# A graph layer with a kernel mixer and routed experts: waits between the mixer's loops, its zero products, and the softmax tables between its blocks

## The chip, the core and the metric

The kernel runs on one core of a Trainium2 chip, as one program. What counts is the device time of one execution in microseconds. TensorE (PE) multiplies, VectorE (DVE) and ScalarE (ACT) work elementwise, GpSimd (POOL) here mostly issues gathers, and SyncE (SP) issues the other transfers.

## What is computed

The input is 3125 nodes of 256 numbers and 50000 edges, sorted by target. The layer adds three things to x: a hyperbolic graph attention, a mixer, and then a feed-forward layer with eight routed experts.

```python
xn = layernorm(x)
# graph attention: 4 heads, softmax over the edges of each target (and a self loop)
alpha = leaky_relu(s_i[dst] + s_j[src], 0.2)
a = exp(alpha - segment_max(alpha, dst)[dst])
out = segment_sum(xj[src] * (a / segment_sum(a, dst)[dst]), dst)
# mixer: 8 heads, attention by positive features over all nodes
phi(z) = exp(z @ proj.T - 0.5 * sum(z * z)) / sqrt(256) + 1e-6
kv = phi_k.T @ v;  attn = phi_q @ kv / (phi_q @ sum(phi_k))
out1 = layernorm(xn + attn @ Wo + bo);  mix = layernorm(out1 + relu(out1 @ W1 + b1) @ W2 + b2)
x = x + graph + mix
x = x + experts(layernorm(x))
```

## The kernel before

T = 25, the other counts follow: a node tile has R = 125 rows, P = 128, D = 256. The mixer's eight heads are done in four pairs g. `mixer_block(True)` (block A) does pairs 0 and 1, `mixer_block(False)` (block B) pairs 2 and 3. Beside the mixer, block A makes the scores of the edges: `edges` in A multiplies one-hot targets (OHT, made by VectorE from RBA, which SyncE loads tile by tile) with SIJ3, VectorE reduces the result into SD, and GpSimd gathers the sources' scores into SJ, 416 gathers. Both lie in the memory of GACC. Block B gathers the neighbours' features (G0B, G1B, four gathers a tile, two tiles ahead), VectorE scales them (RS) and TensorE and VectorE sum them into GACC through banks 6 and 7.

Between the blocks stands the stage of the tables (from L1300): TensorE transposes SJ and SD edge by edge into scores (`score`, L1333), VectorE makes running maxima per segment with scans, carries them across partitions (CRF, CRB, CI), combines them with two masks (HEAD, TAILS, L1445), ScalarE takes exponentials, and AT holds the result. SyncE loads pair 2's weights meanwhile. Each stage is a block with a barrier at its end.

For each pair a block runs, on every engine in its own program order:
- `setup(g)` (TensorE L874, ScalarE L1037, VectorE L1129): the weights' last row is subtracted (L1135, L1136), k and q are transposed (`turn`, L885) and multiplied by proj (L896), v is transposed, the bias goes through Wo (L906, bank 0, copied to BVWO at L1154), and v times Wo is made (L914, banks 2 and 3, copied to WVO at L1156). set_pe and set_v count these steps; SV is the number of VectorE's.
- the first loop (ph = 0): tile 0 clears banks 2 to 5 with products of zeros (L964), each tile makes its products with x in two banks (`products`, L955, needs xtm from ScalarE's `stage`, L1065, and xtl from VectorE's `tile_low`, L1168), squares and exponentials on ScalarE (L1085, L1095), and the sums for the keys one tile later.
- `finish_keys(g)` (TensorE L919, VectorE L1170): KVX, its transpose, its product with WVO (L931), and KVO (L1185, L1187; in block A also the halves KVH and KVL); `fin_v` counts them. `lows` makes the small halves of the queries' weights.
- the second loop (ph = 1): tile 0 makes only projections, from tile 1 on the attention products of the tile before (L1015) use KVO, and VectorE divides and adds into ACC (L1253 to L1260).

The loops are real loops of the hardware, two tiles a turn, with tile 0 and the last tiles written out. At the head of each tile of block A TensorE loads four tile numbers into registers (`steps_tiles`). SyncE in block A issues the transfers RBA one by one; behind pair 0's finish it issues the weights of pair 1 first. GpSimd clears GACC and Z at the head of block B (L834, L835).

## Time and profile before

| | us |
|---|---|
| time, median of 3 runs (2062.09 to 2064.52) | 2063.91 |
| the profiled execution, its own time | 2066.19 |
| its span, first to last instruction | 2064.6 |
| PE busy | 1711.9 (83%) |
| DVE busy | 1265.7 (61%) |
| POOL busy | 950.3 (46%) |
| ACT busy | 847.7 (41%) |

Block A begins near 172 us and ends near 779, the tables end near 840, block B near 1625; the rest is the mixer's own feed-forward, the expert layer and its routing. In the rows, a timeline line gives start, duration, engine, line, operation, result<-operands, count, and in brackets how long the engine had been idle and what it was released by. PEld is TensorE's weight load. "PEclk" is the granted clock as a share of 2.4 GHz.

### The profile page before, as it was taken

The numbers are of one execution on the slowest core, as the hardware profiler recorded it, in microseconds if no ns is written. First come the engines' busy times: TensorE is split into PE (matmuls) and PEld (weight loads), VectorE is DVE, ScalarE is ACT, GpSimd is POOL, SyncE is SP. The second block draws the span as 40 slices with busy tenths as digits, with TensorE's granted clock in tenths as the row PEclk, the third lists the DMA queues.
The fourth block names the chain that finished last, engine by engine and source line by source line (L and its number), as shares of the span: only waits on it lengthen the run. The fifth ranks groups of instructions, "written<-read, shape, count | busy, mean of one in ns | idle before, by whom it ended". The sixth has DMA issues, their size and how long they took to land. (4 is left out here: it accounts for less than half of the span.)

```text
span 2064.6 us, 35015 instructions
## 1 busy us (share of the span) xinstructions
PE 1711.9 (83%) x8845; PEld 1384.9 (67%) x8846; DVE 1265.7 (61%) x3257; ACT 847.7 (41%) x2367; POOL 950.3 (46%) x1061
## 2 busy tenths in 40 slices
PE   1803997998997997799999989998999794629996
PEld 0602675786776887588777777886666582628885
DVE  4685454554444556666667665666767798636775
ACT  1420563663664661333333422332333254625552
POOL 0205777777777700366645554775454200331222
PEclk9956998999998998799999999999999897559998
DMA  3074112111111101122232237226222360473420
GB/s 83 10 148 107 22 31 60 28 26 25 29 31 20 26 25 42 41 79 84 82 102 71 74 93 196 84 84 146 67 66 66 93 124 16 109 209 121 141 86 23
DMA packets 150897, 153.25 MB, mean 74 GB/s; under 512 B 72421, under 2 KB 124066, under 8 KB 150838
## 3 DMA queue, kind: packets, MB, share of 16 engines
q1 hardware_dynamic: 107396, 84.00, 15.6%
q0 software_dynamic: 41760, 67.94, 13.7%
q10 hardware_dynamic: 1684, 0.65, 0.1%
q8 instruction: 24, 0.39, 0.1%
q14 instruction: 33, 0.27, 0.0%
HBM read 123.35 MB, written 32.44 MB: 75 GB/s over the span
## 5 line engine op out<-in xcount | busy, mean ns | idle before, releaser
L843 POOL DMA_INDIRECT GACC<-sj_dram,idxT x416 | 413.4, 994 | 135.2 <-issue 135.2
L1205 DVE TENSOR_TENSOR GACC<-bank,GACC 125x265 f32 x416 | 179.7, 432 | 224.1 <-PE bank L947 133.2
L947 PE MATMUL bank<-RSB,PD 128*125 128x265 f32 x832 | 236.2, 402 | 24.5 <-DVE GACC L1205 24.3
L854 POOL DMA_INDIRECT G1B<-ft_dram,sidxB x208 | 212.8, 1023 | 88.4 <-issue 47.2
L854 POOL DMA_INDIRECT G0B<-ft_dram,sidxB x208 | 206.2, 991 | 94.1 <-issue 53.2
L947 PEld LDWEIGHTS bank<-RSB,PD 128*125 128x125 f32 x832 | 150.3, 190 | 85.5 <-DVE GACC L1205 58.6
L1085 ACT ACTIVATE WqTB<-bank 125x256 f32<-125x256 f32 x200 | 74.8, 379 | 237.5 <-PE bank L955 237.5
L1085 ACT ACTIVATE WqTA<-bank 125x256 f32<-125x256 f32 x200 | 74.9, 380 | 137.3 <-PE bank L955 135.2
L1219 DVE TENSOR_REDUCE GACC<-bank 128x96 f32 (+1 forms) x104 | 26.7, 257 | 167.8 <-PE bank L940 167.8
L1095 ACT ACTIVATE WqTB<-bank,nsqB 125x256 f32<-125x256 f32 x200 | 83.8, 470 | 93.3 <-PE bank L955 93.3
L1972 POOL DMA_INDIRECT out_dram<-O,ids x32 | 34.4, 1074 | 188.6 <-DVEq L2132 181.3
L1543 POOL DMA_INDIRECT buf_dram<-ROW,scidx x25 | 30.2, 1208 | 154.9 <-issue 140.8
L1015 PE MATMUL bank<-KVOB,WvTB 128*125 128x257 f32 x400 | 96.7, 384 | 0.0
L1004 PE MATMUL bank<-XN,WqTB 125*128 (+1 forms) x400 | 94.9, 380 | 0.0
L1095 ACT ACTIVATE WqTA<-bank,nsqA 125x256 f32<-125x256 f32 x200 | 84.1, 472 | 21.5 <-PE bank L955 17.7
L850 POOL COPY sidxB<-idxT 128x4 int32 x104 | 19.9, 191 | 152.1 <-DVE RSB L1236 151.9
L1074 ACT ACTIVATE WvTB<-bank 128x500 f32<-128x500 f32 x50 | 29.4, 588 | 141.2 <-PE bank L970 141.2
L1015 PEld LDWEIGHTS bank<-KVOB,WvTB 128*125 128x125 f32 x400 | 75.8, 190 | 13.0
L1004 PEld LDWEIGHTS bank<-XN,WqTB 125*128 125x128 f32 x400 | 75.7, 189 | 11.8
L955 PE MATMUL bank<-MHB,xtmB 128*125 128x512 f32 x200 | 83.4, 498 | 0.0
L955 PE MATMUL bank<-WHB,xtmB 128*125 128x512 f32 x200 | 76.3, 463 | 3.7 <-DVE KVOB L1187 3.7
L955 PE MATMUL bank<-WHA,xtmA 128*125 128x512 f32 x200 | 69.9, 431 | 11.4 <-issue 11.4
(536 smaller groups left out, 4813.3 us busy)
## 6 DMA issues: line engine op xcount, KB each, us to landing
RBA<-rel_dram SPq DMA_DIRECT2D x104, 125.0 KB
buf_dram<-ZB SPq DMA_DIRECT2D x32, 257.0 KB, 8.4
W1e<-in_L_ffn_w_dram SPq DMA_DIRECT2D x8, 1024.0 KB, 7.1
W2e<-in_L_ffn_w_dram SPq DMA_DIRECT2D x8, 1024.0 KB, 11.0
GACC<-sj_dram,idxT POOLq DMA_INDIRECT x416
BR<-buf_dram POOLq DMA_DIRECT2D x8, 516.0 KB, 7.0
BE<-buf_dram SPq DMA_DIRECT2D x8, 512.0 KB, 4.4
G0B<-ft_dram,sidxB POOLq DMA_INDIRECT x208, 2.8
```

What stands on the lines that cost most here:

```text
L843: pool.indirect_dma_start(out=SJ[:, u, :], out_offset=None, in_=sj_dram, in_offset=bass.IndirectOffsetOnAxis(ap=idxT[:, u:u + 1], axis=0)) ...
L854: pool.indirect_dma_start(out=G[par][:, k, :], out_offset=None, in_=ft_dram, in_offset=bass.IndirectOffsetOnAxis(ap=sidx[:, par, k:k + 1], ...
L947: pe.matmul(bank[6 + k % 2][0:R, 0:265], OH[:, par, k, :], RS[:, par, k, :], start=True, stop=True).then_inc(o_full, 1)
L955: last = pe.matmul(to[0:R, :], one_pass(x_[:, par, k, :]), one_pass(w_[:, k, :]), start=(n + k == 0), stop=(n + k == 3))
L1004: last = pe.matmul(to, EB[:, 1 - par, cols], row(XN, t - 1), stop=last_(t), **kw)
L1015: last = pe.matmul(bank[3 + h][0:R, 0:D + 2 if first else D + 1], p_[:, 2 * h + mb, :], k_[:, 2 * h + mb, :], start=(n == 0), stop=(n == 2 ...
L1074: act.activation(PT[:], bank[2][:, 0:4 * R].rearrange("p (b r) -> p b r", b=4), ACT.Copy, scale=1.0 / 16, bias=EPS_ATT).then_inc(phi_full, 1)
L1085: last = act.activation(EB[:, par, h * D:(h + 1) * D], bank[0][0:R, h * D:(h + 1) * D], ACT.Square, scale=SCALE * 0.5 ** 0.5, accum_out=sq ...
L1095: last = act.activation(EB[:, par, h * D:(h + 1) * D], bank[1][0:R, h * D:(h + 1) * D], ACT.Exp, bias=nsq[:, par, h:h + 1])
L1205: v.tensor_tensor(acc, bank[6 + k % 2][0:R, 0:265], acc, ALU.add).then_inc(o_used, 1)
L1543: pool.indirect_dma_start(out=buf_dram, out_offset=bass.IndirectOffsetOnAxis(ap=sidx[:, t:t + 1], axis=0), in_=ROW[:, t, :], in_offset=Non ...
L1972: pool.indirect_dma_start(out=out, out_offset=bass.IndirectOffsetOnAxis(ap=ids[:, par, j:j + 1], axis=0), in_=O[:, par, j, :], in_offset=N ...
```

## The change

1. SD's layout becomes head by head (edges of one head next to each other), and ScalarE copies SJ head by head to SS at the start of the tables; the scores read these.
2. BVWO goes to another memory (LAST["k"]) and has its own step of set_v (SV = 7). At the end of setup TensorE waits for that step alone; the wait for WVO stands ahead of the zero products, which move behind tile 0's other products and are done in one pass.
3. VectorE's `tile_low` of tile 0 moves into setup and into `finish_keys`; ScalarE's wait at the end of its setup goes.
4. The wait for fin_v at the end of TensorE's `finish_keys` moves into the tiles of the second loop, from tile 1 on.
5. The subtraction of the last row (`without_last`) moves, for the second pair of a block, into the last tile of the first pair; the wait for att_used moves behind the transposes of k.
6. In the tables the second mask's part of the combination is made by ScalarE into M, and VectorE takes one maximum over all heads. ScalarE then clears GACC, which GpSimd did at the head of block B.

```diff
@@ -653,7 +653,7 @@
 SJ = flat[:, 0:SB * P * GH].rearrange("p (s h) -> p s h", h=GH)
-SD = flat[:, SB * P * GH:3 * SB * P * GH].rearrange("p (s h) -> p s h", h=2 * GH)
+SD = flat[:, SB * P * GH:3 * SB * P * GH].rearrange("p (h s) -> p h s", h=2 * GH)
@@ -712,7 +712,7 @@
         spare = WTs["v"][:].rearrange("p c d -> p (c d)")
-        BVWO = spare[:, 0:PW]
+        BVWO = LAST["k"][:]
@@ -761,7 +761,7 @@
-        SV, SA, SPE = 6, 2, 7
+        SV, SA, SPE = 7, 2, 7
@@ -831,7 +831,6 @@
             else:
-                pool.memset(GACC[:], 0.0).then_inc(p_ready, 1)
@@ -839,7 +838,7 @@
                     if u == 64:
-                        pool.memset(SD[:, STEPS:, :], 0.0)
+                        pool.memset(SD[:, :, STEPS:], 0.0)
@@ -875,7 +874,6 @@
                 pe.wait_ge(e_full, done(2 * g * T - 1))
-                pe.wait_ge(att_used, done(g * T - 1))
@@ -886,6 +884,7 @@
                 turn("k", 0, set_v, SV * g + 1)
+                pe.wait_ge(att_used, done(g * T - 1))
@@ -914,6 +913,7 @@
@@ -931,7 +931,6 @@
                 last.then_inc(fin_pe, 1)
-                pe.wait_ge(fin_v, 1 + 3 * g + 3)
@@ -959,11 +958,10 @@
                     regs = steps_tiles(mybir.EngineType.PE, u) if first else None
-                    if ph == 0 and zero(t):
-                        for b in range(4):
-                            pe.matmul(bank[2 + b][:, 0:D + 2], zr[:], zw[:], start=True, stop=False, skip_group_check=True)
...
+
+                        pe.wait_ge(fin_v, 1 + 3 * g + 3)
@@ -988,6 +986,11 @@
                         edges(ue, 2, 4, regs)
+                    if ph == 0 and zero(t):
+
+                        pe.wait_ge(set_v, SV * (g + 1))
+                        for b in range(4):
+                            pe.matmul(bank[2 + b][:, 0:D + 2], one_pass(zr[:]), one_pass(zw[:]), start=True, stop=False, skip_group_check=True)
@@ -1050,7 +1053,6 @@
                 last.then_inc(set_a, 1)
-                act.wait_ge(set_pe, SPE * g + 7)
@@ -1126,15 +1128,19 @@
-            def setup(g):
-                c(v.tensor_copy(bcp[:], bc[:, 4 * g:4 * g + 4]))
-                c(v.tensor_copy(BVB, bcp[:].unsqueeze(2).to_broadcast([P, 4, P])))
+            def without_last(g):
...
+
+            def setup(g):
+                if g == g0:
+                    without_last(g)
+                c(v.tensor_copy(bcp[:], bc[:, 4 * g:4 * g + 4]))
+                c(v.tensor_copy(BVB, bcp[:].unsqueeze(2).to_broadcast([P, 4, P])))
@@ -1150,8 +1156,10 @@
                 last.then_inc(set_v, 1)
+                tile_low(0, 0, 2 * g * T)
+                v.wait_ge(set_pe, SPE * g + 6)
+                v.tensor_copy(BVWO, bank[0][:]).then_inc(set_v, 1)
                 v.wait_ge(set_pe, SPE * g + 7)
-                v.tensor_copy(BVWO, bank[0][:])
@@ -1180,6 +1188,7 @@
                 lows(g)
+                tile_low(0, 0, (2 * g + 1) * T)
@@ -1206,8 +1215,8 @@
                 def tile(t, par, B, Q, u):
-                    if zero(t):
-                        tile_low(t, par, B)
+                    if ph == 1 and g == g0 and last_(t):
+                        without_last(g + 1)
@@ -1216,7 +1225,7 @@
-                        v.tensor_reduce(SD[:, bass.ds(4 * u, 4), :], bank[6][:, 0:96].rearrange("p (k s c) -> p k c s", s=3, c=2 * GH),
+                        v.tensor_reduce(SD[:, :, bass.ds(4 * u, 4)].rearrange("p c k -> p k c"), bank[6][:, 0:96].rearrange("p (k s c) -> p k c s", s=3, c=2 * GH),
@@ -1312,6 +1321,7 @@
     FI = sb("FI", [P, SB * P], ctx=ctx)
+    zero = sb("zero", [P, 1], ctx=ctx)
@@ -1333,8 +1343,8 @@
-        source = lambda h: lambda b: SJ[:, b * P:(b + 1) * P, h]
-        target = lambda k: lambda b: SD[:, b * P:(b + 1) * P, k]
+        source = lambda h: lambda b: SS[:, h, b * P:(b + 1) * P]
+        target = lambda k: lambda b: SD[:, k, b * P:(b + 1) * P]
@@ -1343,6 +1353,7 @@
         for h in range(GH):
+            pe.wait_ge(ev_a, h + 1)
@@ -1356,7 +1367,7 @@
         last.then_inc(tr, 1)
-        pe.wait_ge(ev_a, 6)
+        pe.wait_ge(ev_a, 10)
@@ -1375,6 +1386,9 @@
+
+        for h in range(GH):
+            act.activation(SS[:, h, :], SJ[:, :, h], ACT.Copy).then_inc(ev_a, 1)
@@ -1385,6 +1399,13 @@
+
+        act.wait_ge(ev_v, 5)
+        for h in range(GH):
+            for b in range(SB):
+                last = act.activation(M[:, h, b * P:(b + 1) * P], TAILS[:, b, :], ACT.Identity, bias=CI[:, 1, b, h:h + 1])
+        last.then_inc(ev_a, 1)
+        act.activation(GACC[:].rearrange("p t c -> p (t c)"), zero[:].to_broadcast([P, T * 265]), ACT.Copy).then_inc(p_ready, 1)
@@ -1411,11 +1432,12 @@
         c(v.tensor_copy(D0L[:, 0:SB * P], d0))
+        v.memset(zero[:], 0.0)
...
         for h in range(GH):
-            c(leaky(XS, h, bank[h][:], h + 1))
+            c(leaky(XS, h, bank[h][:], GH + h + 1))
@@ -1428,22 +1450,24 @@
         v.tensor_copy(TRB[:], bank[1][0:GH, :])
-        v.wait_ge(ev_a, 5)
+        v.wait_ge(ev_a, 9)
...
         for h in range(GH):
-            last = leaky(SS, h, bank[(6, 7, 4, 5)[h]][:], 7 + h)
+            last = leaky(SS, h, bank[(6, 7, 4, 5)[h]][:], 11 + h)
...
         v.wait_ge(tr, 12)
-        c(v.tensor_copy(CI[:].rearrange("p k b h -> p (k b h)"), bank[2][:, 0:2 * SB * GH]))
-        for k, mask in enumerate((HEAD, TAILS)):
-            for h in range(GH):
-                for b in range(SB):
-                    own = M2[:, h, b * P:(b + 1) * P]
-                    last = v.scalar_tensor_tensor(out=own, in0=mask[:, b, :], scalar=CI[:, k, b, h:h + 1], in1=own, op0=ALU.add, op1=ALU.max)
-            c(last)
+        v.tensor_copy(CI[:].rearrange("p k b h -> p (k b h)"), bank[2][:, 0:2 * SB * GH]).then_inc(ev_v, 1)
+        v.wait_ge(ev_v, 5)
+        for h in range(GH):
+            for b in range(SB):
+                own = M2[:, h, b * P:(b + 1) * P]
+                last = v.scalar_tensor_tensor(out=own, in0=HEAD[:, b, :], scalar=CI[:, 0, b, h:h + 1], in1=own, op0=ALU.add, op1=ALU.max)
+        c(last)
+        v.wait_ge(ev_a, 15)
+        c(v.tensor_tensor(M2[:], M2[:], M[:], ALU.max))
```

## Rows read from the trace of the kernel before

**Rows 1.** Windows: busy us of each engine, granted clock; block B's first loop.

```profile
868.00:1035.00 167.00, 163.10 (x714) 134.06 (x714) 104.70 (x285) 57.62 (x202) 106.24 (x130) 0.98 0.28 80
```

**Rows 2.** Timeline of TensorE at the end of setup, pairs 0 and 1.

```profile
210.53 3.80 PE L964 MATMUL bank<-zw,zr 1*128 1x258 f32 x8 [3.72 <-issue]
214.25 1.22 PE L955 MATMUL bank<-WHA,xtmA 128*125 128x512 f32 x2
...
509.06 2.34 PE L964 MATMUL bank<-zw,zr 1*128 1x258 f32 x8 [3.50 <-issue]
511.33 1.22 PE L955 MATMUL bank<-WHA,xtmA 128*125 128x512 f32 x2
```

**Rows 3.** Timeline of TensorE at the end of setup, pair 2.

```profile
866.87 2.00 PE L964 MATMUL bank<-zw,zr 1*128 1x258 f32 x8 [1.98 <-DVE WoSB L1156]
868.80 1.08 PE L955 MATMUL bank<-WHB,xtmB 128*125 128x512 f32 x2
```

**Rows 4.** Timeline behind the finish of pairs 0, 1 and 2.

```profile
358.90 0.35 DVE L1197 TENSOR_SCALAR OHTA<-RBA,iota_p 125x512 bf16<-125x512 bf16 x1 [5.42 <-DMA RBA<-rel_dram]
359.64 1.22 PE L955 MATMUL bank<-WHA,xtlA 128*125 128x512 f32 x2 [3.90 <-DVE xtlA L1168]
...
646.65 1.19 PE L955 MATMUL bank<-WHA,xtmA 128*125 128x512 f32 x2 [5.45 <-issue]
...
1042.33 0.73 PE L955 MATMUL bank<-WHB,xtmB 128*125 128x512 f32 x2 [1.83 <-DVE KVOB L1187]
```

**Rows 5.** Windows behind the setups of pairs 0, 1, 2 and a finish.

```profile
214.20:220.00 5.80, 5.80 (x18) 3.92 (x17) 0.00 (x0) 1.34 (x6) 4.28 (x5) 0.50 0.07 2
511.30:516.00 4.70, 4.70 (x13) 3.38 (x13) 0.00 (x0) 1.34 (x6) 3.48 (x5) 0.50 0.06 1
646.60:650.40 3.80, 3.75 (x10) 2.72 (x11) 0.00 (x0) 0.82 (x4) 2.88 (x4) 0.50 0.07 2
869.20:872.20 3.00, 3.00 (x8) 2.30 (x7) 0.00 (x0) 0.58 (x3) 1.78 (x3) 0.50 0.09 19
```

**Rows 6.** Timeline at the head of pair 1's setup.

```profile
482.68 0.73 DVE L1214 TENSOR_TENSOR PTLA<-WvTA,PTHA 128x500 fp32r<-128x500 f32 x1 [0.43 <-ACT PTHA L1078]
...
488.65 1.07 PE L885 MATMUL bank<-ident,S0A 128*128 128x128 f32 x8 [3.41 <-DVE S0A L1136]
...
489.02 0.74 DVE L1136 SCALAR_TENSOR_TENSOR S1A<-lastqA,lessA,S1A 128x512 f32<-128x512 f32 x1
```

**Rows 7.** Tables: weight loads by tile (ns min/median/max), then the timeline.

```profile
L1333 PEld LDWEIGHTS bank<-ident,GACC x128: 308/335/338, 779.9 to 815.9; 128*128 128x128 f32 x128
...
L1342 PEld LDWEIGHTS bank<-ident,FI x4: 132/140/142, 799.4 to 799.9; 128*128 128x128 f32 x3, 32*128 32x128 f32 x1
...
799.22 0.60 ACT L1376 ACTIVATE XS<-bank 128x512 f32<-128x512 f32 x1 [4.06 <-PE bank L1333]
...
818.06 4.29 DVE L1445 SCALAR_TENSOR_TENSOR M<-HEAD,CI,M 128x128 f32<-128x128 f32 x16
...
828.16 0.63 ACT L1390 ACTIVATE XS<-XS 128x512 f32<-128x512 f32 x1 [11.09 <-DVE XS L1449]
```

**Rows 8.** Timeline at the head of block B.

```profile
840.02 5.62 POOL L834 MEMSET GACC<- 128x6625 f32 x1 [118.41 <-POOLq L1300]
...
840.25 5.87 DVE L1130 COPY bcpB<-bcB 128x4 f32<-128x4 f32 x1
...
848.07 1.06 ACT L1040 ACTIVATE WHB<-early 128x1024 fp32r<-128x1024 f32 x1 [9.38 <-DVE early L1136]
...
848.12 3.65 PE L885 MATMUL bank<-ident,early 128*128 128x128 f32 x16 [9.30 <-DVE early L1136]
```

**Rows 9.** Waits in block B's first loop: who for whom, us, times, longest.

```profile
POOL sidxB L850 <- DVE RSB L1236: 26.4, 25, 11.2
```

**Rows 10.** GpSimd's index copies by tile, second loops of pairs 2 and 3.

```profile
L850 POOL COPY sidxB<-idxT x21: 183/183/186, 1069.4 to 1211.6; 128x4 int32 x21
...
L850 POOL COPY sidxB<-idxT x19: 183/183/185, 1464.5 to 1606.1; 128x4 int32 x19
```

## Prediction

> **What bounds the kernel now.** I read the page's busy shares and slices first, then the stages in windows, then the timeline around each point that the change touches. The windows show that inside the mixer's loops TensorE is busy nearly all the time: 163.1 of 167 us in the first loop of block B [rows 1]. So the loops are bound by TensorE, and a microsecond by which TensorE enters a loop earlier is a microsecond off the end, as long as nothing else holds the loop. What is left is between the loops, where TensorE stands, and in the softmax tables between the two blocks. GpSimd's gathers don't hold block B: in its first loop GpSimd waited 26.4 us for VectorE's r_full, 25 times [rows 9].
>
> There are two blocks (A: pairs 0 and 1, B: pairs 2 and 3), so four setups and four finishes, and one table stage.
>
> **1. The end of each setup.** Before, TensorE waits for set_v = 6 at the end of setup, which VectorE gives only after three copies that start when the last products end; then come the zero products, then the first products of tile 0. The idle ahead of the zero products and their own length are in [rows 2] and [rows 3]. Pair 0: products start at 214.25, and the last products of setup ended at 210.53 - 3.72 = 206.81: 7.4 us. Pair 1: 511.33 - (509.06 - 3.50) = 5.8 us. Pair 2: 868.80 - (866.87 - 1.98) = 3.9 us; pair 3 repeats pair 2 with 3.9. After the change TensorE needs only BVWO, copied while the last products run, and xtl, which ScalarE and VectorE now make during the last products. Block A has one thing more in this gap: TensorE loads four tile numbers into registers, about 1.6 us of "issue". Within the loops the same loads vanish behind queued products, so I charge half of it, 0.8 us (bounds 0 and 1.6). Starts: 6.6 + 5.0 + 3.9 + 3.9 = 19.4 us (17.8 to 21.0).
>
> The zero products don't vanish, they move behind tile 0's second products. Eight records took 3.80 us at the low clock and 2.00 at the high one [rows 2, 3], 0.25 us a record at the high clock. In one pass there are four records, each at most as long as before, so at most 1.0 us at the high clock; I take half of it, 0.5 us, as for one pass in the place of two. In tile 1 TensorE waits for the exponentials anyway, so most of it is hidden: I charge 0.3 each, 1.2 us in all (bounds 0 and 4). Their wait for set_v = 7, behind which all of tile 1 is queued, is over by then: VectorE's copies end 2 us after the products of setup. xtl, now ahead of these copies in VectorE's queue, waits for ScalarE's xtm, which follows ScalarE's last copy of setup and is ready before.
>
> **2. The end of each finish.** TensorE waits for fin_v (KVO ready) before tile 0, which doesn't need it. Idle before tile 0: 5.45 us for pair 1 and 1.83 for pair 2 [rows 4]; pair 3 repeats pair 2 with 1.83. In block A the register load is again in it, minus 0.8. The wait moves to tile 1, ahead of its transposes and products; VectorE had KVO ready about 4 us after the products of finish, and tile 0 takes 3 us at the high and 5 at the low clock, so at worst 1 us comes back in pair 1. Sum: 4.65 + 1.8 + 1.8 = 8.3 us (6.5 to 9.1). **Pair 0 gives nothing**: its tile 1 waits for the transfer RBA, which SyncE issues behind the weights of pair 1, and these wait for KVO. VectorE sat 5.42 us until 358.90 for it and TensorE restarted at 359.64 [rows 4]; KVO comes when it did, so TensorE only waits longer there. The moved wait is also met in every tile of the second loops. [...] I charge 1 us in all (0 to 5 for 100 tiles).
>
> **3. The clock after each gap.** After each of these gaps the granted clock fell to its lower level, 1.2 GHz, for a while: 5.8 us in pair 0, 4.7 in pair 1 and 3.8 after its finish, 3.0 in pair 2 [rows 5], and in block B three more such stretches (after the finish of pair 2, after the setup and the finish of pair 3). With these at 2.7 to 3.0 us each the stretches make 26 us, and at twice the clock the work in them takes half: 13 us. What came before each fall was a stand of 2 to 5.6 us, and this stand is what the change removes. Finishes keep other stands (for KVX and KVXT), so some falls will remain. I take 9 us (0 to 13).
>
> **4. The k products of pairs 1 and 3.** VectorE's four subtractions of the last row (0.74 us the last of them, 2.6 in all) stood ahead of the transposes of k: TensorE sat 3.41 us [rows 6]. They move to the head of the last tile, on VectorE still. They stand there ahead of PTLA, for which TensorE waits, and VectorE had only 0.43 us free there [rows 6]. So in pair 1 the last attention products come 2.2 us later, and then the transposes start at once, but their copies wait for VectorE, which has the same work as before less the gap. I get 0.65 us for pair 1 and, the same way with a gap of 1.2 us ahead of the sums, 1.2 for pair 3: 1.9 us (0 to 3). The wait for att_used now lets k through and holds only q. ScalarE's copy WH comes from the same source and has slack.
>
> **5. The tables.** TensorE's weight loads of SJ and SD are strided (16 and 32 bytes between elements): 335 ns each, against 140 for the contiguous FI [rows 7], and as they overlap by a tenth, 0.255 against 0.12 us apart. A head has 16 of them and 8 of the penalty at 0.16, which gives 4.66 us a head, and ScalarE indeed waited 4.06 us between copies of 0.60 [rows 7]. Contiguous, a head takes 3.1 us, and VectorE's two scans and maximum (3.2 us a head) bind instead. ScalarE's first copy to SS delays the start by 0.6, and the first two blocks ran at the low clock, where the load is no shorter. VectorE then starts head 3 at 795.1, not 799.9: 4.8. The 32 loads for SS heads 0 and 1 shrink from 7.7 to 3.7 us and those for heads 2 and 3 too; VectorE then sets the time: masks to 801.2, the carries' copies and scans 3.6 us, four maxima 2.6, CI 0.2. CI is ready near 807.6 against 818.0: 10.4 us. From there two sets of 16 operations of 4.29 us each ran one behind the other on VectorE [rows 7]. Now one set goes to ScalarE. The nearest pair of biased activations stands 0.37 us apart at 256 elements; with 0.84 ns an element (0.63 us at 512 [rows 7], 1.06 at 1024 [rows 8]) 128 elements take 0.26, 4.2 us in all. VectorE's new wait for them has the first exponential behind it. A maximum over 2048 elements follows (about 2.3 us; four maxima of 512, at 0.69 as in [rows 6], would be 2.8). VectorE gains 2.0. But ScalarE then clears GACC, 6625 elements, about 5.8 us by the same slope, and its exponentials stand behind it: CI to first exponential was 10.1 us (828.16 - 818.06) and becomes 10.5. The rest of the chain, ScalarE bound, keeps its length. Sum: 10.4 - 0.4, less 0.3 for a head start of the clock that may fall in the new idle: **9.7 us** (2 to 11.5).
>
> By the Trainium skill (ScalarE: Activation LUTs, What ACT_TABLE_LOAD costs) an operation with a pointer bias is about 280 ns and 0.833 ns an element, and neighbours overlap by 93 ns; estimated from that page, the 16 masks take 4.7 us, and the sum for the tables would be 9.2.
>
> **6. The start of block B.** GpSimd cleared GACC in 5.62 us, and beside it VectorE's copy of 128x4 took 5.87 us [rows 8] where the same line takes 0.16 to 0.18 for the other pairs: it was held. TensorE started k at 848.12 after 9.30 us [rows 8]. Now nothing of that size runs on GpSimd (Z's 0.53 stays), and the subtractions of k (1.4 us) come first: start at 1.7 us into the block against 8.1. **6.4 us** (5.8 to 6.6).
>
> **Sum.** 19.4 + 8.3 - 1.2 - 1.0 + 9 + 1.9 + 9.7 + 6.4 = 52.5 us. The profiled execution took 2066.2 us (span 2064.6 and 1.6 around it): 2013.7. The median of the runs is 2.3 lower than that execution: **2011**. With all bounds good 2000, with all bad about 2038.
>
> **The rivals.**
> Clock stays: the falls remain since the stands inside finish and the tables remain. For it: a fall followed even a stand of 2 us. Against: each fall follows the very stands removed. Term 3 is gone: 2020.
> Tables give nothing: the strided loads aren't what costs, or their gain ends behind ScalarE's clearing. Then +0.6 for the copies and +0.4 for ScalarE: term 5 is -1, 2022. Against: 335 against 140 ns.
> Gathers bind: TensorE enters block B's loops 4 us earlier, but VectorE's RS for the first tile comes only 1 us earlier in pair 2. GpSimd had only about 1 us a tile free (26.4 over 25 [rows 9]). If up to 3 us come back at both setups: 2017.
> Some moved wait is still the last one (xtl, BVWO, WVO), so that the starts gain half: 14 less, 2025.
> Slower: the loops of B have no fixed pace. Tiles of the second loop take 7.11 us in pair 2 and 7.87 in pair 3 (first and last start of 21 and 19 tiles) [rows 10], with TensorE and VectorE handing banks 6 and 7 to each other. If the earlier entry puts the other 78 tiles a further 0.76 us apart, 59 us are lost: 2070. It decides from 0.67 us a tile. Against: only 0.43 of the 0.76 is new work in pair 3, the order within a tile is unchanged.
>
> **How the numbers follow.** Forecast 0.60 (2003 to 2019 alone), clock stays 0.14, half the starts 0.08, tables give nothing 0.07, gathers bind 0.06, slower 0.03, no change 0.02. Range 2000 to 2032: it takes in the rivals but the last two and pairs of them. A measurement of this kernel can tell about 0.2% (4 us). Faster 0.95, same 0.02, slower 0.03.
>
> **What would show it.** Products of tile 0 within 2 us of setup's last products in four places; zero products in four records each, behind tile 0; granted clock above 0.9 in these stretches; pair 0's tile 1 still waiting for RBA; loads from SS and SD near 140 ns; first exponential right behind a 6 us operation on ScalarE; no long copy at B's start. A pace of B's tiles other than 6.3, 7.1 and 7.9 us would make the prediction wrong.

## The result and the profile after

| | before | after |
|---|---|---|
| median of 4 runs, us | 2064.22 | 2002.82 (1999.56 to 2008.62) |
| ratio | | 0.9695 (95%: 0.9676 to 0.9714) |
| the profiled execution, its own time and span | 2066.19, 2064.6 | 2008.62, 2007.0 |

61.4 us less by the medians and 57.6 by the profiles, where 52.5 were predicted (2011 us). The profiled execution of after is the slowest of its four: at a mean granted clock of 0.917 it spans 2007.0 us, the others 1997.9, 2001.2 and 2001.1 at 0.921 to 0.922. So two traces of the same kernel can lie 9 us apart, and below I go by stages. A stand below is a stretch in which an engine waits.

The first loop of block B, the windows view with the columns of [rows 1]: the loop is as full as it was (163.10 of 167 us again), and from tile 0's first products to the finish it takes 162.1 us, 162.8 before, so what is gained ahead of it is kept. The four others are the stretches behind the three setups and pair 1's finish, as in [rows 5]: the granted clock, 0.50 before, is 1.00.

```profile
823.00:990.00 167.00, 163.10 (x721) 134.16 (x720) 108.23 (x291) 57.72 (x202) 107.91 (x130) 0.99 0.28 81
205.50:211.00 5.50, 5.50 (x29) 3.89 (x27) 2.13 (x5) 3.41 (x9) 4.00 (x5) 1.00 0.06 5
497.50:503.00 5.50, 5.50 (x29) 3.91 (x28) 2.67 (x6) 2.82 (x9) 4.16 (x5) 1.00 0.08 10
621.60:626.00 4.40, 3.39 (x18) 2.36 (x19) 4.26 (x10) 2.19 (x8) 2.94 (x2) 1.00 0.02 0
823.20:826.20 3.00, 3.00 (x14) 2.21 (x12) 2.60 (x7) 1.16 (x6) 0.00 (x0) 1.00 0.00 0
```

The timeline of after around the moved waits (start, duration, engine, line, operation, count, idle before and its releaser). Rows without a bracket follow their predecessor at once.

```profile
205.54 0.82 PE L954 MATMUL bank<-WHA,xtmA 128*125 128x512 f32 x2
208.83 0.74 PE L993 MATMUL bank<-zw,zr 1*128 1x258 f32 x4
...
326.95 6.68 PE L931 MATMUL bank<-WoSA,WkTA 128*128 128x256 f32 x16 [1.38 <-DVE WkTA L1188]
349.93 0.35 DVE L1206 TENSOR_SCALAR OHTA<-RBA,iota_p 125x512 bf16<-125x512 bf16 x1 [12.36 <-DMA RBA<-rel_dram]
350.66 1.21 PE L954 MATMUL bank<-WHA,xtlA 128*125 128x512 f32 x2 [11.42 <-DVE xtlA L1176]
...
478.40 0.55 PE L1018 MATMUL bank<-KVHA,PTHA 128*125 128x258 f32 x1 [4.05 <-DVE PTLA L1223]
481.11 1.91 PE L883 MATMUL bank<-ident,S0A 128*128 128x128 f32 x8
497.53 0.81 PE L954 MATMUL bank<-WHA,xtmA 128*125 128x512 f32 x2
621.58 0.71 PE L954 MATMUL bank<-WHA,xtmA 128*125 128x512 f32 x2 [0.17 <-issue]
823.21 0.82 PE L954 MATMUL bank<-WHB,xtmB 128*125 128x512 f32 x2
1193.38 0.85 PE L954 MATMUL bank<-WHB,xtmB 128*125 128x512 f32 x2
```

Against [rows 2 to 4]: tile 0's first products stood at 214.25, 511.33 and 868.80 and behind the finish of pair 1 at 646.65. No "issue" idle is left ahead of them, 0.17 at the most: the register loads run while products are queued. Two waits have grown: RBA at pair 0's finish is now 11.42 us of TensorE (3.90 before), and PTLA in the last tile 4.05 (2.10 before).

The tables and the head of block B, against [rows 7] and [rows 8]: first weight loads by tile (ns min/median/max), then the timeline.

```profile
L1343 PEld LDWEIGHTS bank<-ident,GACC x96: 186/192/338, 754.7 to 778.2; 128*128 128x128 f32 x96
L1343 PEld LDWEIGHTS bank<-ident,SS x32: 192/192/338, 754.3 to 767.0; 128*128 128x128 f32 x32
```

```profile
753.14 4.14 ACT L1391 ACTIVATE SS<-GACC 128x512 f32<-128x512 f32 x4 [5.03 <-PEq L694]
762.50 0.60 ACT L1387 ACTIVATE XS<-bank 128x512 f32<-128x512 f32 x1 [2.08 <-PE bank L1343]
765.18 0.60 ACT L1387 ACTIVATE XS<-bank 128x512 f32<-128x512 f32 x1 [2.08 <-PE bank L1343]
782.39 0.19 DVE L1462 COPY CI<-bank 128x32 f32<-128x32 f32 x1
782.62 4.78 ACT L1406 ACTIVATE M<-TAILS,CI 128x128 f32<-128x128 f32 x16 [3.44 <-DVE CI L1462]
787.30 5.71 ACT L1408 ACTIVATE GACC<-zero 128x6625 f32<-128x6625 f32 x1
787.50 2.29 DVE L1470 TENSOR_TENSOR M<-M 128x2048 f32<-128x2048 f32 x1 [0.59 <-ACT M L1406]
792.91 0.61 ACT L1411 ACTIVATE XS<-XS 128x512 f32<-128x512 f32 x1
...
804.75 0.53 POOL L834 MEMSET ZB<- 128x514 f32 x1 [84.67 <-POOLq L1309]
806.48 3.65 PE L883 MATMUL bank<-ident,early 128*128 128x128 f32 x16 [2.93 <-DVE early L1136]
807.52 0.25 DVE L1142 COPY bcpB<-bcB 128x4 f32<-128x4 f32 x1
```

TensorE now makes a head in 2.68 us (4.66 before), VectorE binds with 3.24. The loads of 338 ns are those at the head of the stage, at the low clock. The first exponential comes right behind the clearing, and the copy that had taken 5.87 us takes 0.25.

Where the 57.6 us came from, as the difference in start of the same work in both traces (column 2), and what the prediction's terms give for the same stretch (its 9 us for the clock shared out by the lengths in [rows 5]):

| stretch | measured | predicted |
|---|---|---|
| setup and first loop, pair 0 | 11.1 | 8.3 |
| finish and second loop, pair 0 | -4.0 | -0.2 |
| k products, pair 1 | 0.6 | 0.65 |
| rest of setup, first loop, pair 1 | 8.5 | 6.3 |
| finish and second loop, pair 1 | 10.55 | 5.7 |
| tables | 8.55 | 9.7 |
| start of block B | 6.0 | 6.4 |
| setup, pair 2 | 4.9 | 4.6 |
| finish and second loop, pair 2 | 4.5 | 2.55 |
| k products, pair 3 | 2.0 | 1.2 |
| setup, pair 3 | 5.1 | 4.6 |
| first loop, pair 3 | -4.25 | 0 |
| finish, pair 3 | 4.55 | 2.55 |
| what follows | -0.5 | 0 |

### The profile page after: what moved, and what is told of

Read it like the earlier page. It is cut to its first block and busy times, and to the rows that moved or that the text cites. A ratio compares the mean times of both kernels' runs of the same rounds, so it can differ in the third digit from the quotient of the medians.

```text
span 2007.0 us, 35007 instructions
## 1 busy us (share of the span) xinstructions
PE 1673.9 (83%) x8829; PEld 1355.6 (68%) x8830; DVE 1259.7 (63%) x3243; ACT 862.3 (43%) x2388; POOL 933.8 (47%) x1060
## 5 line engine op out<-in xcount | busy, mean ns | idle before, releaser
L853 POOL DMA_INDIRECT G1B<-ft_dram,sidxB x208 | 208.4, 1002 | 88.4 <-issue 47.5
L853 POOL DMA_INDIRECT G0B<-ft_dram,sidxB x208 | 200.9, 966 | 94.1 <-issue 53.2
L1018 PEld LDWEIGHTS bank<-KVOB,WvTB 128*125 128x125 f32 x400 | 76.3, 191 | 13.4
L2051 PE MATMUL bank<-W2l,Hh 128*128 128x256 f32 (+1 forms) x256 | 75.1, 294 | 0.0
```

Source lines behind the costliest of these rows:

```text
L853: pool.indirect_dma_start(out=G[par][:, k, :], out_offset=None, in_=ft_dram, in_offset=bass.IndirectOffsetOnAxis(ap=sidx[:, par, k:k + 1], ...
L1018: last = pe.matmul(bank[3 + h][0:R, 0:D + 2 if first else D + 1], p_[:, 2 * h + mb, :], k_[:, 2 * h + mb, :], start=(n == 0), stop=(n == 2 ...
L2051: last = pe.matmul(bank[6 + j % 2][0:m, 0:D], one_pass(h_[:, f, j * P:j * P + m]), one_pass(w_[:, par, f, :]), start=(n == 0), stop=(n == ...
```

## The experiments

All start from the changed kernel. Each group ran on one chip, beside its own runs of before (2066.93, 2065.36 and 2064.12 us for a, b and c). The changed kernel itself was not run again beside them, so a difference of a few us between two medians says little, and where intervals overlap the traces have to decide.

| run | median us | ratio to before (95%) |
|---|---|---|
| changed kernel | 2002.82 | 0.9695 (0.9676 to 0.9714) |
| a1 clearing on GpSimd | 2007.05 | 0.9725 (0.9691 to 0.9760) |
| a2 setup waits for all | 2018.49 | 0.9781 (0.9745 to 0.9816) |
| a3 the same, filled | 2014.55 | 0.9761 (0.9731 to 0.9791) |
| a4 finish waits | 2013.44 | 0.9744 (0.9710 to 0.9777) |
| b1 RBA first | 1989.44 | 0.9626 (0.9605 to 0.9648) |
| b2 last row later | 2002.09 | 0.9698 (0.9677 to 0.9719) |
| b3 clearing paced | 1997.36 | 0.9682 (0.9649 to 0.9715) |
| b4 finish filled | 2001.34 | 0.9691 (0.9673 to 0.9709) |
| c1 SJ strided | 2005.43 | 0.9728 (0.9702 to 0.9753) |
| c2 last row in setup | 2008.32 | 0.9734 (0.9715 to 0.9752) |
| c3 masks on VectorE | 1998.62 | 0.9686 (0.9669 to 0.9703) |
| c4 together | 1978.78 | 0.9590 (0.9572 to 0.9607) |

**a1.** GACC is cleared by GpSimd again.

```diff
+                        pool.memset(GACC[:], 0.0).then_inc(p_ready, 1)
                         pool.memset(Z[:], 0.0).then_inc(p_ready, 1)
...
-                act.activation(GACC[:].rearrange("p t c -> p (t c)"), zero[:].to_broadcast([P, T * 265]), ACT.Copy).then_inc(p_ready, 1)
```

> Changed kernel with one part undone: GpSimd clears GACC at the head of block B again, ScalarE no longer does it ahead of the exponentials. The changed kernel took 2002.8 us. My theory (part 6): VectorE's ops at the head of the block are held beside the 5.6 us clearing, so the k products of pair 2 start 6.4 us later after the block's start (about 8.1 us in instead of 1.7); ScalarE's first exponential comes up to 1.7 us earlier, since it no longer stands behind the clearing. Net +4.7 us: 2007.5. Rival: only the 128x4 copy was ever held, and as the subtractions of the last row now stand ahead of it, they run at once and the k products start on time: -1.7 us, 2001.

+4.2 us by the medians. Its timeline:

```profile
800.59 5.62 POOL L834 MEMSET GACC<- 128x6625 f32 x1 [77.45 <-POOLq L1310]
802.32 3.47 PE L884 MATMUL bank<-ident,early 128*128 128x128 f32 x16 [2.93 <-DVE early L1137]
802.69 0.75 DVE L1137 SCALAR_TENSOR_TENSOR early<-lastqB,lessB,early 128x512 f32<-128x512 f32 x1
803.36 3.34 DVE L1143 COPY bcpB<-bcB 128x4 f32<-128x4 f32 x1
```

By the medians that is the size of my theory (4.7), but the intervals of a1 and of the changed kernel overlap, and the way is another. The k transposes start on time (1.69 us into the block, 1.68 in after), and the subtraction beside the clearing takes its usual 0.75. Only the 128x4 copy is held, until the clearing ends (806.2), and with it the copies of k behind it: the k products start 7.91 us into the block instead of 5.12. By the last products of setup the delay is 4.1, less the 1.6 by which the first exponential comes earlier (8.89 us behind CI instead of 10.52): 2.5 by the traces. So with the subtractions ahead of the copy, the clearing still costs 2.8 to 4.1 of the 6.4 us of part 6, and the new order alone gains the rest. In before's order the copy stood ahead of the subtractions of k for 5.87 us, so there the clearing by itself would be worth about 5.6 (an estimate from this row and the 0.25 of after; no run has it).

**a2, a3.** TensorE waits for all copies at the end of setup; a3 fills that wait in block A.

```diff
+                        if first:                     # a3 alone
+                            for _ in range(14):
+                                pe.matmul(bank[7][:, 0:P], ident[:], ident[:], start=True, stop=True)
-                        pe.wait_ge(set_v, SV * g + 6)
+                        pe.wait_ge(set_v, SV * g + 7)
```

> Changed kernel, but TensorE waits at the end of each setup for all of VectorE's copies (WVO too) as before; the zero products stay behind tile 0. My theory (terms 1 and 3): four stands of about 2 us come back (two copies of 0.65 us and the signals; the first copy and xtl now run earlier), 8 us, and after each the granted clock falls to 0.5 for 3 to 5 us, which costs 1.5 to 2.5 us each: +14 to +18 in all, about 2018. Rival (the clock does not depend on a stand this short): stands alone, +8, about 2011.

> As the kernel before it (TensorE waits for all copies at the end of each setup), but in block A TensorE makes 14 products of ident by ident into an unused bank during the wait, about 2 us of work at the high clock. Nobody reads them. If the stand brings the clock down (my theory of term 3), tile 0 of pairs 0 and 1 now runs at the high clock (0.31 us a bf16 product instead of 0.6) and the kernel is 3 to 5 us faster than the one without them. If the clock falls for another reason, or not at all, it is as fast as that one or up to 1 us slower.

(The products with WH are of fp32r and not bf16, see [rows 8].)

+15.7 us for a2 by the medians, 3.9 less for a3. Tile 0's first products and what stood ahead of them, pairs 0, 1 and 2 of a2, then pair 1 of a3:

```profile
210.93 0.71 PE L954 MATMUL bank<-WHA,xtmA 128*125 128x512 f32 x2 [3.26 <-issue]
...
506.18 1.04 PE L954 MATMUL bank<-WHA,xtmA 128*125 128x512 f32 x2 [3.01 <-issue]
507.03 1.05 PE L954 MATMUL bank<-WLA,xtmA 128*125 128x512 f32 x2
...
831.40 0.73 PE L954 MATMUL bank<-WHB,xtmB 128*125 128x512 f32 x2 [1.38 <-DVE WoSB L1164]
```

```profile
497.54 3.29 PE L919 MATMUL bank<-ident 128*128 128x128 f32 x28
500.71 0.70 PE L957 MATMUL bank<-WHA,xtmA 128*125 128x512 f32 x2
501.25 0.64 PE L957 MATMUL bank<-WLA,xtmA 128*125 128x512 f32 x2
```

A stand costs its length: from setup's last products to the end of the first loop a2 loses 3.5 us in pair 0, 4.9 in pair 1 and 1.65 in pair 2, and 1.6 up to the zero products in pair 3, 11.7 in all. (Pair 3's first loop then gave 3.5 back: 164.5 us from its zero products against 167.9 in after; b3 is about this loop.) The register load is the larger half of the 3.0 to 3.3 in block A: in block B the stand is 1.38. The clock fell after one of the four (granted 0.52 from 506.2 to 509.2 us), and there 1.5 us of the 4.9 were its own: with the same wait filled, pair 1's stretch is 1.55 shorter. That is one execution against one, and a stand of 3.26 us had not brought the clock down in pair 0; the medians of a2 and a3 lie 3.9 us apart, but their intervals overlap. So it is not shown that filling keeps the clock up. My theory's size is confirmed for the stands; of its falls there was one instead of four, and the rest of the medians' 15.7 is not explained by these traces.

**a4.** The wait for KVO stands at the end of finish again.

```diff
                         last.then_inc(fin_pe, 1)
+                        pe.wait_ge(fin_v, 1 + 3 * g + 3)
...
-                                pe.wait_ge(fin_v, 1 + 3 * g + 3)
```

> Changed kernel, but the wait for KVO stands again at the end of each finish, ahead of tile 0, as before. My theory (term 2): nothing for pair 0 (its tile 1 waits for the transfer RBA either way), 3.7 us for pair 1, 1.8 each for pairs 2 and 3, so +7.3, and with a low clock after the stand of pair 1 and perhaps the others another 2 to 4: +10, about 2013. Rival: tile 1 waits anyway (for the exponentials and KVO), so that half of it was hidden: +4, 2007.

+10.6 us. For pair 1 the idle ahead of tile 0 is 5.47 us again, and finish and second loop are 6.65 longer; for pairs 2 and 3 the idle is 1.83 us each: 10.3. (Pair 2's stretch up to the next setup is only 0.3 longer, since its finish products took 3.72 us here and 5.41 in after.) For pair 0 nothing (154.2 us from finish's products to the next setup in after, 153.9 here). The load of registers is in the 5.47, so it is not 3.7. With the wait out of the tiles, a tile of block A's second loops takes 5.058 and 5.018 us here (starts of the one-hot targets, 18 tiles each), with it 5.061 and 5.018 in after: the wait that tiles now meet costs nothing, where I charged 1 us in all.

**b1.** SyncE's order at pair 0's finish.

```diff
-                            targets(2 * HB * (g - g0) + 1, HB)
+                            targets(2 * HB * (g - g0) + 1, HB + 1 if g == g0 else HB)
                         if g == g0:
                             sp.wait_ge(fin_v, 1 + 3 * (g + 1))
-                            weights(g + 1)
+                            load_weights(sp, WS, LAST, WoS, g + 1, lambda i: targets(HB + 2 + i, 1))
```

(in block A; `load_weights` calls its last argument with 0 to 4 between its transfers, and the targets that follow start 6 later).

> Changed kernel (2002.8 us), with SyncE's order at pair 0's finish mended: the transfer RBA for tile 1 of the second loop goes out before SyncE waits for KVO and issues pair 1's weights, and one RBA transfer goes out between each two of the weight transfers. My theory (the part of term 2 that was costed at nothing for pair 0): TensorE's stand of 11.4 us in tile 1 is SyncE's order alone. It goes, and the low clock after it (5 us at half speed, 2.5 us): -10 to -13, about 1991. Rival: RBA lands late behind the 512 KB weight transfers whoever is issued first, so that two or three tiles wait 2 to 3 us each: -4 to -6, about 1998.

-13.4 us. The stand of 11.42 is gone, TensorE waits 1.16 for KVLA:

```profile
333.93 0.81 PE L962 MATMUL bank<-WHA,xtmA 128*125 128x512 f32 x2
338.42 0.64 PE L976 MATMUL bank<-ident,WqTA 125*128 125x125 f32 x4 [1.16 <-DVE KVLA L1208]
```

From finish's products to pair 1's k transposes it takes 139.4 us, against 154.2 in after and 149 to 151 in eight of the other runs. These have to be compared like with like: with finish's products at the low clock, as here (6.43 us for the 16), the stretch takes 153.4 to 154.2 us in after, a2 and a4, which makes 14 to 15 us; with them at the high clock (3.72 us) it takes 149.6 to 150.7 in seven runs with the old order and 136.4 in c4, which makes 13 to 14. My theory stands: it was the order of one queue.

**b2, c2.** VectorE's subtractions of the last row, in two other places.

```diff
-                            if ph == 1 and g == g0 and last_(t):   # b2: to behind PTL, and in block B behind sums(u - 1, regs, 0, 2)
-                                without_last(g + 1)                # c2: to the head of setup(g)
```

> Changed kernel, with VectorE's four subtractions of the last row in the last tile of pairs 0 and 2 behind what TensorE waits for there (behind PTL in block A, behind the first two sums in block B) instead of ahead of it. The changed kernel shows TensorE standing 4.05 us for PTL in pair 1's setup and 3.28 us for GACC ahead of pair 3's. My theory (term 4, 1.9 us predicted, with a cost in it that was avoidable): -2 in pair 1 and -1 in pair 3, about 2000. Rival: VectorE has the same work up to the copies of k, for which TensorE waits next, so the stand only moves behind the k transposes: 0 to -0.5.

> Changed kernel, but VectorE's subtractions of the last row of pairs 1 and 3 stand in the setup again, ahead of the copies of k, as before. Theory (term 4 as predicted): +1.9 us (0.65 in pair 1, 1.2 in pair 3). Rival, after the run with the subtractions moved later in the last tile made no difference: VectorE's work is the bound between the last tile and the copies of k wherever they stand, and the move was worth 0 to 0.5 us. In the trace: TensorE stands 3.4 us ahead of the k transposes again, and about 4 us less ahead of the last tile's last products.

b2 is at -0.7 us, no difference. TensorE's stand for PTLA falls from 4.05 to 2.04 us (before had 2.10), and stands of 1.50 and 0.80 appear behind it:

```profile
474.88 0.35 PE L1018 MATMUL bank<-KVHA,PTHA 128*125 128x258 f32 x1 [2.04 <-DVE PTLA L1221]
...
478.93 1.09 PE L883 MATMUL bank<-ident,S1A 128*128 128x128 f32 x8 [1.50 <-DVE ACC L1271]
480.81 3.72 PE L895 MATMUL bank<-projT,WkTA 128*128 128x256 f32 x16 [0.80 <-DVE WkTA L1146]
```

VectorE's work binds there, wherever it stands. c2 is at +5.5 by the medians; its trace shows +2.0 ahead of pair 3's k transposes and nothing against after in pair 1, so term 4 is shown in pair 3 (2.0 for 1.2). Pair 1 is not resolved: from the last but one tile's ACC to setup's last products c2 takes 19.5 us and the runs with the new order 18.6 to 19.6, by the clock they had there. What the medians have beyond 2.1 us stays open; this execution had a clock of 0.917, as the profiled one of after.

**b3.** The 32 transfers that clear buf_dram go out one by one.

```diff
                             for k in range(XE * SLOT // P):
+                                if k > 0:
+                                    sp.wait_ge(z_out, 16 * k)
                                 sp.dma_start(buf_dram[k * P:(k + 1) * P, :], Z[:]).then_inc(z_out, 16)
```

> Changed kernel, with SyncE's 32 transfers that clear buf_dram (257 KB each), at the start of pair 3's first loop, issued one after the landing of the other instead of all at once. The changed kernel shows VectorE waiting 4.0 us in tile 1 of that loop for the gathered rows G0B while the DMA engines are over 90% busy, and before's 1.3 us. My theory (what became of the gain between pair 3's setup and its finish, 4 us in the traces): the gathers queue behind these transfers. Then the wait falls below 1 us and the loop is 2.5 to 4 us shorter: about 1999.5. Rival: the gathers are late because GpSimd issues them late (it waits for r_full of the tile before), then nothing changes: 2003; the worst case is that the loads behind the paced transfers land later than the end of the first loop, which nobody waits for.

-5.5 us by the medians (0.9682, whose interval overlaps that of after). The traces decide. GpSimd's last issue for tile 1 of pair 3, VectorE's wait there and the transfers of that stretch (count, KB each, median us from issue to landing), after:

```profile
1203.84 1.04 POOL L853 DMA_INDIRECT G0B<-ft_dram,sidxB  x1 [0.30 <-issue]
1212.97 0.68 DVE L1241 TENSOR_TENSOR PD<-iota_f,relT 128x500 f32<-128x500 f32 x1 [3.99 <-DMA G0B<-ft_dram,sidxB]
1216.38 0.73 PE L954 MATMUL bank<-WHB,xtlB 128*125 128x512 f32 x2 [3.24 <-DVE xtlB L1176]
...
buf_dram<-ZB SPq DMA_DIRECT2D x17, 257.0 KB, 13.3
```

and before, from 1250 to 1282 us, then b3, from 1190 to 1222:

```profile
buf_dram<-ZB SPq DMA_DIRECT2D x6, 257.0 KB, 13.5
G0B<-ft_dram,sidxB POOLq DMA_INDIRECT x8, 4.9
...
buf_dram<-ZB SPq DMA_DIRECT2D x10, 257.0 KB, 2.9
G0B<-ft_dram,sidxB POOLq DMA_INDIRECT x8, 3.3
```

The gathers were issued 9 us before their rows were there, so the rival (a late issue) is out: they stood in the DMA engines beside 257 KB writes that took 13.3 us to land. Paced, these take 2.9, the gathers 3.3 (4.9 in before), VectorE no longer waits, and the loop takes 162.3 us from its zero products to finish's products, against 167.9 in after, 164.4 to 165.0 in seven of the other unpaced runs and 166.0 to 166.8 in three. VectorE's wait is between 0.56 and 3.99 us in all eleven traces of changed kernels without pacing, and absent in the two with it (b3 and c4). This is the place where pair 3's first loop lost its 4.25 us. About 2.6 of it are there against most runs; the rest came with a low clock behind the stand of 3.24 us (granted 0.59 from 1216.4 to 1220.0 us in after).

**b4.** Both stands inside finish are filled in block A.

```diff
+                        if first:
+                            for _ in range(6):
+                                pe.matmul(bank[7][:, 0:P], ident[:], ident[:], start=True, stop=True)
                         pe.wait_ge(fin_v, 1 + 3 * g + 1)    # and the same ahead of the wait for + 2
```

> Changed kernel, with 6 products of ident by ident into an unused bank (1.4 us at the high clock, nobody reads them) in each of the two stands inside the finishes of pairs 0 and 1 (1.51 us for KVX and 1.38 us for its transpose). In the traces of one and the same code there the 16 products of finish took 3.72 us in some executions and 6.68 in others. Theory A (the stands bring the clock down): with the stands filled they take 3.72 both times, tile 0 too, and the kernel is 1.5 to 3 us faster. Theory B (where the clock falls depends on something else, such as when the loop ends): it stays a matter of chance and the time is the same or 0.5 us worse.

-1.5 us by the medians, within the interval; the four runs lie within 1.3 us (2000.83 to 2002.10), those of after within 9. Finish's products run at the high clock in both pairs, and again in c4: four of four with the stands filled, against 12 of 24 in block A's finishes without. That speaks for theory A, but half the unfilled ones ran high too, so four of four can be chance (1 in 16), and the gain in time is not told from the noise.

**c1.** The scores' sources are read from SJ, 16 bytes apart.

```diff
-                source = lambda h: lambda b: SS[:, h, b * P:(b + 1) * P]
+                source = lambda h: lambda b: SJ[:, b * P:(b + 1) * P, h]
```

> Changed kernel (2002.8 us), but TensorE loads the source scores from SJ again, with 16 bytes between elements, for the 16 loads of 4 heads each (SD stays contiguous; ScalarE's copies to SS stay too). By the 335 ns loads of the kernel before, which were of both strides: SJ's loads are back near 0.25 us apart instead of 0.12, so 8 of a head's loads are slow, a head takes about 3.9 us on TensorE instead of 3.1, above VectorE's 3.23: 0.5 to 0.7 us a head, +2 to +3 us in the stage and in all. 
ScalarE's copies show the pace of a head:

```profile
759.50 0.60 ACT L1387 ACTIVATE XS<-bank 128x512 f32<-128x512 f32 x1 [3.04 <-PE bank L1343]
763.14 0.60 ACT L1387 ACTIVATE XS<-bank 128x512 f32<-128x512 f32 x1 [3.04 <-PE bank L1343]
```

3.64 us a head instead of 2.68, for 8 strided loads of 24. TensorE binds again, CI comes 29.99 us into the stage instead of 28.33 (in the runs whose stage began at the high clock, as this one): +1.7, and +2.6 by the medians, whose intervals overlap.
**c3.** Both sets of masks on VectorE, none on ScalarE.

```diff
-                for h in range(GH):        # ScalarE
-                    for b in range(SB):
-                        last = act.activation(M[:, h, b * P:(b + 1) * P], TAILS[:, b, :], ACT.Identity, bias=CI[:, 1, b, h:h + 1])
...
+                for k, mask in enumerate((HEAD, TAILS)):        # VectorE, as before
-                c(v.tensor_tensor(M2[:], M2[:], M[:], ALU.max))
```

> Changed kernel, but both sets of 16 mask operations run on VectorE again (two times 4.3 us), without ScalarE's 16 and the maximum over 2048 elements; ScalarE still clears GACC, now as soon as it is through with SS. From CI to the first exponential the changed kernel took 10.5 us (4.9 masks beside ScalarE's, 2.3 maximum, 1.4 more; the exponential stood 1.7 behind the clearing). Theory: the split itself gains 2 us and the clearing behind it eats 1.7; without the split the clearing is hidden and the chain is that of before, 10.1 us: -0.4 to 0, about 2002.6. Rival: the chain through VectorE sets the rest of the stage (its subtractions feed all four exponentials), so the split gains at its end what it loses at its head: +2, 2004.8.

1998.6 us, not to be told from after. CI to the first exponential is 10.33 us (10.52 in after), and from there to GpSimd's first instruction of block B it is 11.84 in both. The split of the masks brings nothing as long as the clearing stands behind it.

**c4.** b1, b3 and b4, and ScalarE's clearing in two halves, the first in its 3.44 us of idle time ahead of the masks.

```diff
+                act.activation(gflat[:, 3312:], zero[:].to_broadcast([P, T * 265 - 3312]), ACT.Copy)
                 act.wait_ge(ev_v, 5)
...
-                act.activation(GACC[:].rearrange("p t c -> p (t c)"), zero[:].to_broadcast([P, T * 265]), ACT.Copy).then_inc(p_ready, 1)
+                act.activation(gflat[:, 0:3312], zero[:].to_broadcast([P, 3312]), ACT.Copy).then_inc(p_ready, 1)
```

> A version meant to beat both: the changed kernel with RBA's transfers put between the weights' (13.4 us in a run alone), the clearing of buf_dram paced (5.4 by medians, 2.6 by the loop's length against the other runs), the two stands in block A's finishes filled (1.5 by medians), and ScalarE's clearing of GACC in two halves, the first in its idle 3.4 us ahead of the masks, the second behind them, so that the first exponential no longer stands behind it (1.7). If these are independent: 2002.8 - 13.4 - 2.6 - 1.5 - 1.7 = 1983.6 us, down to 1981 with the medians' value for the pacing. If the gain of the first gives the finish of pair 0 what the filling would have given: 1985.

1978.8 us, 24 below the changed kernel and 85 below before; the sum of the parts was 1983.6, or 1981 with the medians' value for the pacing. The exponential no longer waits for the clearing (8.89 us behind CI, 1.6 less):

```profile
770.59 2.95 ACT L1426 ACTIVATE GACC<-zero 128x3312 f32<-128x3312 f32 x1
774.57 0.63 ACT L1429 ACTIVATE XS<-XS 128x512 f32<-128x512 f32 x1 [1.03 <-DVE XS L1491]
```

## Why the prediction held, and where it did not

The time lay in the range, 8 us below the forecast and at the edge of the forecast's own case (2003 to 2019). Part of that closeness is luck: stage by stage in the table above the prediction was 15.4 us too low in some places and 10.2 too high in others, and these misses largely cancel. Point by point:

- **The end of each setup (19.4).** 22.4 by tile 0's first products. a2 gives back 10.4 of it there, so the share of the wait is shown; the other 12.0, the zero products that stood ahead of tile 0 (10.1 us in the four places) and copies that start earlier, is read from the traces alone. Mis-sized was the register load: charged at half, 0.8 us in each of two places, it is hidden whole, since products are queued ahead of it; that is 1.6 of the miss of 3.0. The zero products take 0.74 us now, and what of it counts (I charged 0.3) no run isolates. Pair 0 also gained 0.9 us ahead of setup's last products, 0.65 of it as VectorE's small copies of the bias now stand behind the subtractions; I had not seen that.
- **The end of each finish (8.3).** Right for pairs 2 and 3 (1.83 each, a4). Pair 1 gave 6.65 and not 4.65: the register load again, and the clock. The 1 us that I charged for the moved wait in all tiles is shown by no run: with it or without it a tile takes the same time to 0.003 us (a4).
- **Pair 0's finish "gives nothing".** The named cause is right (RBA behind the weights, a4 and b1), but it cost 4.0 us: about 3.0 because finish's products ran at the low clock (6.68 us for 16 instead of 3.72), the rest behind a stand that had grown from 3.90 to 11.42. In the runs of the same order whose finish products were at the high clock the stretch takes 149.6 to 150.7 us, before's 150.6, so "nothing" is right there. I had written that TensorE only waits longer there, and not asked whether the stand could be had: 13.4 us lay in that order.
- **The clock (9).** The sign is right and in this trace the size was low. The stretches of [rows 5] run at 1.00; behind setups and pair 1's finish they gave 2.4, 2.4, 0.6, 0.8 and 1.65, and pair 1's finish products another 2.7, where before's were low (6.42 us instead of 3.72). With 0.9 for pair 1's transposes of KVX and about 2.3 for each finish of pairs 2 and 3, less the 3.0 of pair 0's finish, that is some 13 us. But the place of a fall is not fixed by the code (below), so no sum of single stretches is exact to better than some 5 us. The rival "clock stays" is refuted: no trace of a changed kernel but a2's has a fall behind a setup of block A, where before has two. That a stand alone brings the clock down is not shown: three of a2's four left it up.
- **k products (1.9).** 0.6 in pair 1 and 2.0 in pair 3, where I had 0.65 and 1.2. c2 shows pair 3's and does not resolve pair 1's.
- **Tables (9.7).** 8.5, and 9.4 where the stage begins at the high clock. The loads are what cost (c1). The loads took 192 ns and not the 140 of FI, but one starts every 0.11 us, so a head takes 2.68 us instead of my 3.1. Mis-sized: ScalarE's four copies to SS took 4.14 us instead of 2.4, and the heads' start at the low clock lasted longer, so the last scan came 2.9 us earlier instead of 4.8. ScalarE's 16 masks took 4.78 us (I took 4.2; the estimate from the Trainium skill, ScalarE: Activation LUTs, What ACT_TABLE_LOAD costs, was 4.7). From the copy of CI to the first exponential it took 10.32 us before and 10.52 after: 0.2 lost, where I had 0.4.
- **Start of block B (6.4).** 6.4 at the k transposes. I had put it down to GpSimd's clearing, and in before's order most of it was; a1 shows that the new order alone gains 2.0 to 3.6 of it with the clearing still there.
- **Gathers don't hold block B.** This step failed, in one place: GpSimd's pace was no limit, as I said from [rows 9], but the first gathers of pair 3 stood in the DMA engines beside the clearing of buf_dram (b3). The rival had 3 us for it at each setup, for another reason; it was 4.25 in this trace, at one setup, and less in most others. Before's 1.31 us of the same wait was in the trace, and I had not looked for waits on DMAs.
- **Slower by another pace of the tiles.** No: 7.09 us in pair 2 and 7.82 in pair 3, the answers to [rows 10]:

```profile
L849 POOL COPY sidxB<-idxT x21: 183/185/463, 1012.1 to 1153.9; 128x4 int32 x21
...
L849 POOL COPY sidxB<-idxT x19: 183/184/187, 1400.8 to 1541.6; 128x4 int32 x19
```

## What to carry to other kernels

Where a wait between two loops is moved back to its consumer, go through each queue that feeds the first tiles behind it (here RBA on SyncE, the gathers beside bulk writes): the next stand is there, and mending the order of one queue brought 13.4 us, more than any single wait. Bulk transfers that nobody waits for can go out one at a time beside gathers that a loop waits for (b3). Before moving work off a busy engine, look at what is queued behind it at its new place: the masks on ScalarE gained nothing until the clearing behind them was cut in two.

## What the runs showed of the hardware

- The same code with the same stands does not always see the same clock. Ahead of pair 0's finish products stood 1.51 and 1.38 us each time; the 16 products took 3.72 us in before and in a3, and 6.68 in after. After a stand of 3.26 us the clock was up, after one of 3.01 it was down (both in a2).
- A VectorE copy of 128x4 is held for as long as GpSimd's clearing runs beside it (5.87 us and 3.34 instead of 0.25), but a subtraction of 128x512 beside the same clearing is not (0.75, a1).
- At the high clock weight loads of 128x128 fp32 took 192 ns contiguous, 325 with 16 bytes between elements (c1) and 335 with 16 or 32 together in before. At the low clock the contiguous ones took up to 338.
- Four of ScalarE's copies of 128x512 fp32 with 16 bytes between elements (SS from SJ) took 4.14 us; one from a bank, contiguous, takes 0.60.
